# A two-layer transformer block on one core: a new order for the first stacks, query loads issued by SyncE, PSUM rings of three and four

## The edit

- The two rings of PSUM banks are three for ScalarE and four for VectorE, instead of four and three.
- The stacks of the first batch are copied in two halves by head pairs, each with its own semaphore; the first units wait for the first half, and those of the ninth slot for the second. `first_w` holds the columns of the projection in an order that puts each half's heads together. The high part is copied as soon as its cast is done; ScalarE casts the middle part and VectorE subtracts, straight from the PSUM bank, for q and k of batches 0 and 1.
- q and k of batch 1 are computed in the opening; its `parts` have buffers of their own.
- SyncE issues the query copies from the third stack on, and all the loads of circulants, biases, `raw_fc` and `raw_proj`, the last ones in slots 2 to 14. GpSimd keeps the key copies and the queries of the second stack.
- The maximum for int4 goes over the partitions by a transpose and a matmul instead of GpSimd's all-reduce.
- GpSimd normalises with two instructions of 128x512 instead of four of 128x128 with both operations.
- VectorE's memsets of `v_ones` stand ahead of its first statistics.

```diff
-ACT_BANKS, DVE_BANKS = 4, 3
+ACT_BANKS, DVE_BANKS = 3, 4
...
-    ("w", 0): {"absmax": 0.2, "hankel": 4.8, "int4": 7.9, "low_rank": 10.9, "circulants": 12.9, "bias_order": 12.9,
+    ("w", 0): {"absmax_row": 0.2, "absmax_all": 1.2, "int4": 2.9, "low_rank": 10.9, "circulants": 12.9, "bias_order": 12.9,
...
-    ("q", 1): {"q": 0.5, "k": 1.5, "v": 2.9},
+    ("q", 1): {"v": 2.9},
...
-                       for _t, _part, _after in (("q", 0, 0.1), ("q", 1, 0.6), ("q", 2, 1.1),
-                                                 ("k", 0, 1.6), ("k", 1, 2.2), ("k", 2, 2.7))}
+                       for _t, _part, _after in (("q", 0, 2.6), ("q", 1, 6.6), ("q", 2, 6.7),
+                                                 ("k", 0, 0.1), ("k", 1, 0.9), ("k", 2, 1.6))}
+SIDE_AT[LOADS[1]] |= {"load_q0": 0.8, "load_q1": 0.85, "load_q2": 0.87}
...
-START = [("q", "norm", 0), ("w", "weights_turned", 0), ("w", "weights_1", 0), ("w", "weights_2", 0),
-         ("w", "weights_3", 0), ("q", "scale", 0), ("q", "norm", 1), ("q", "turn", 0), ("q", "q", 0), ("q", "k", 0),
-         ("q", "v", 0), ("q", "scale", 1), ("q", "turn", 1)]
+START = [("q", "norm", 0), ("w", "weights_turned", 0), ("w", "weights_1", 0), ("q", "scale", 0), ("w", "weights_2", 0),
+         ("q", "turn", 0), ("w", "weights_3", 0), ("q", "norm", 1), ("q", "scale", 1), ("q", "q", 0), ("q", "k", 0),
+         ("q", "v", 0), ("q", "turn", 1), ("q", "q", 1), ("q", "k", 1)]
...
# SyncE
+        def first_rows(t, h, part):
+            for term, half in loads_of(t, part):
+                to, first = HALF * half + term * HEAD_DIM, HALF * half + HALF // 2 * h
+                yield ((q_stack if t == "q" else k_stack)[0][to:to + HEAD_DIM, PAIR_HALF * h:PAIR_HALF * (h + 1), :],
+                       parts[(t, 0)][first:first + HALF // 2, part, :])
...
+            def load_first_q(h, part):
+                if h == 0 and part == 0:
+                    sp.wait_ge(first_high["q"], 1)
+                elif h == 0 and part == 1:
+                    sp.wait_ge(act_read, ACT_AT[("q", "q", 0)] + 1)
+                elif h == 0:
+                    sp.wait_ge(low_ready[(0, "q")], 1)
+                for dst, src in first_rows("q", h, part):
+                    sp.dma_start(dst, src).then_inc(first_loaded[("q", h)], 16)
...
+            def load_q(chain, part, run):
+                number, n = LOADS.index((chain, run)), LOADS.index((chain, run)) % 2
+                l = 0 if chain == "q" else 1
+                if part == 0:
+                    sp.wait_ge(act_full, last_tile((number - 1) * PHASE_SLOTS - 1) + 1)
+                    sp.wait_ge(act_read, ACT_AT[(chain, "q", run)] + 1)
...
+                for term, half in loads_of("q", part):
...
+            for h in range(2):
+                for part in range(3):
+                    load_first_q(h, part)
+            for w, c in enumerate((wq_c, wk_c, wv_c, wo_c)):
...
             load_max_rows(0)
+            sp.wait_ge(doubled, 16 * 8)
+            for w in range(4):
...
                     if kind == "max":
                         load_max_rows(what)
+                    elif kind == "side" and what[1].startswith("load_q") and LOADS.index((what[0], what[2])) > 1:
+                        load_q(what[0], int(what[1][-1]), what[2])
+                load_late(s)
...
# GpSimd, normalise
-                for b in range(BLOCKS):
-                    last = pool.tensor_scalar(normed[k][:, b, :], x[:, b, :], mean_var[k][:, b, 0:1], rstd[k][:, b:b + 1],
-                                              ALU.subtract, ALU.mult)
-                last.then_inc(normed_ready[k], 1)
+                means = mean_var[k][:, :, 0:1].to_broadcast([P, BLOCKS, P])
+                scales = rstd[k][:].rearrange("p (b o) -> p b o", o=1).to_broadcast([P, BLOCKS, P])
+                pool.tensor_tensor(normed[k][:], x[:], means, ALU.subtract).then_inc(centred, 1)
+                runs_centred[0] += 1
+                pool.wait_ge(centred, runs_centred[0])
+                pool.tensor_tensor(normed[k][:], normed[k][:], scales, ALU.mult).then_inc(normed_ready[k], 1)
...
# TensorE
-                if slot % PHASE_SLOTS == 0 and u == 0 and k == 0:
-                    if slot == 0:
-                        pe.wait_ge(first_q_loaded, STACK_DONE)
+                if slot in (0, PHASE_SLOTS // 2) and u == 0 and k == 0:
+                    for t in "qk":
+                        pe.wait_ge(first_loaded[(t, slot // (PHASE_SLOTS // 2))], STACK_DONE)
...
# VectorE, opening
+            dve.wait_ge(act_full, ACT_AT[("q", "turn", 0)] + 1)
+            side("q", "scale", 1)
+            for n in range(2):
+                for t in "qk":
+                    dve.wait_ge(first_high[t], n + 1)
+                    dve.tensor_tensor(first_rest[t][:], act_bank(("q", t, n))[:], parts[(t, n)][:, 0, :], ALU.subtract
+                                      ).then_inc(rest_ready[(0, t)], 1)
+                    dve.wait_ge(act_read, ACT_AT[("q", t, n)] + 1)
+                    dve.tensor_tensor(parts[(t, n)][:, 2, :], first_rest[t][:], parts[(t, n)][:, 1, :], ALU.subtract
+                                      ).then_inc(low_ready[(0, t)], 1)
...
# ScalarE
+                    if number < 2:
+                        act.copy(split_parts[:, 0, :], bank[:]).then_inc(first_high[step], 1)
+                        act.wait_ge(rest_ready[(0, step)], number + 1)
+                        act.copy(split_parts[:, 1, :], first_rest[step][:]).then_inc(act_read, 1)
...
```

More of the change, by code:

```diff
@@ L286, in build_program @@
         wk = [sb(f"wk{l}", [P, P]) for l in range(2)]
+        first_w = {t: sb(f"first_w{t}", [P, P]) for t in "qk"}
         wv = [sb(f"wv{l}", [P, P]) for l in range(2)]
@@ L317, in build_program @@
         full = {t: sb(f"full_{t}", [P, TOKENS]) for t in "qk"}
-        rest, first_rest = sb("rest", [P, TOKENS]), sb("first_rest", [P, TOKENS])
-        parts = {t: sb(f"parts_{t}", [P, 3, TOKENS], BF16) for t in "qk"}
+        rest = sb("rest", [P, TOKENS])
+        first_rest = {t: sb(f"first_rest_{t}", [P, TOKENS]) for t in "qk"}
+        parts = {(t, n): sb(f"parts_{t}{n}", [P, 3, TOKENS], BF16) for t in "qk" for n in range(2)}
         heads_all_t = sb("heads_all_t", [P, TOKENS])
@@ L342, in build_program @@
         inverted = sem("inverted")
-        first_q_loaded = sem("first_q_loaded")
+        first_high = {t: sem("first_high_" + t) for t in "qk"}
+        first_loaded = {(t, h): sem(f"first_loaded_{t}{h}") for t in "qk" for h in range(2)}
+        second_q_loaded = sem("second_q_loaded")
         q_loaded, k_loaded = ([sem(f"{t}_loaded{n}") for n in range(2)] for t in "qk")
@@ L439, in load_max_rows @@
                                  max_rows[group % 2][16 * a:16 * a + 16, :]).then_inc(max_loaded[group % 2], 16)
-            for part in range(3):
-                load_first_q(part)
+            def load_q(chain, part, run):
[4 more added lines that the diff above has]
+                    sp.wait_ge(act_read, ACT_AT[(chain, "q", run)] + 1)
+                elif part == 1:
+                    sp.wait_ge(middle_ready[(l, "q")], run - 1 if chain == "q" else run + 1)
+                else:
+                    sp.wait_ge(low_ready[(l, "q")], run + 1)
+                for term, half in loads_of("q", part):
+                    first = HALF * half + term * HEAD_DIM
+                    sp.dma_start(q_stack[n][first:first + HEAD_DIM, :, :],
+                                 parts[("q", n)][HALF * half:HALF * half + HALF, part, :]).then_inc(q_loaded[n], 16)
@@ new lines, in load_late, with spread @@
+            def load_late(slot):
+                def spread(dst, src):
+                    sp.dma_start(dst, src.rearrange("(o n) -> o n", o=1).to_broadcast([P, P])).then_inc(late_loaded, 16)
+                if slot == 2:
+                    spread(linear_bias[:], ffn_bias)
+                    spread(out_bias[:], wo_b)
+                elif slot == 6:
+                    for b in range(BLOCKS):
+                        spread(v_bias[:, b * P:(b + 1) * P], wv_b)
+                elif slot == 10:
+                    sp.dma_start(raw_fc[:], w_fc.rearrange("(f p) c -> p f c", p=P)).then_inc(late_loaded, 16)
+                elif slot == 14:
+                    sp.dma_start(raw_proj[:], w_proj).then_inc(late_loaded, 16)
@@ new lines, in _ @@
+            for h in range(2):
+                for part in range(3):
+                    load_first_q(h, part)
+            for w, c in enumerate((wq_c, wk_c, wv_c, wo_c)):
+                twice = circ_ap[w:w + 1, :].rearrange("o (r n) -> o r n", r=2)
+                for r in range(2):
+                    sp.dma_start(twice[:, r, :], c.rearrange("(o n) -> o n", o=1)).then_inc(doubled, 16)
+            for k, b in enumerate((wq_b, wk_b)):
+                sp.dma_start(bias_rows[:, k, :], b.rearrange("(o n) -> o n", o=1)).then_inc(hankel_loaded, 16)
@@ L514, in normalise @@
                     pool.wait_ge(act_full, ACT_AT[turn[:2] + (run - 1,)] + 1)
```

(94 more changed lines are left out.)

88 lines of the change are left out of this document (45 added, 43 removed).

## The program it belongs to

```python
x = x + L0_attn(layernorm(x), ...)   # causal, scale 8 ** -0.5, effective q, k, v weights from products
x = x + L0_ffn(layernorm(x), ...)    # y @ int4(kernel) + bias + (y @ a) @ b ; int4 needs max(abs(kernel))
x = x + L1_attn(layernorm(x), ...)   # q, k, v, out by circulant matrices, with biases; not causal
x = x + L1_ffn(layernorm(x), ...)    # relu(x @ fc.T) ** 2 @ proj.T, then five spiking steps, counted
```

## Baseline

| | |
|---|---|
| median of three runs | 522.21 us |
| profiled execution, its own time | 527.24 us |
| its span | 525.4 us |
| mean granted TensorE clock | 0.886 of full speed |
| PE, DVE, ACT, POOL busy | 80%, 68%, 56%, 51% of the span |

### Its profile

The page is one execution under the profiler, slowest core; times in us unless marked ns, Lnnn a source line. Parts: engine busy times, 40 slices in busy tenths (PEclk is TensorE's granted clock), DMA queues, the critical chain, the costliest instruction groups (busy, mean ns, idle before and its releaser), DMA issues.

```text
span 525.4 us, 9614 instructions
## 1 busy us (share of the span) xinstructions
PE 418.6 (80%) x3621; PEld 175.4 (33%) x3621; DVE 357.1 (68%) x775; ACT 291.9 (56%) x610; POOL 268.9 (51%) x387
## 2 busy tenths in 40 slices
PE   4407979979996889799958988779989879888582
PEld 2203434545452433123524423122222312232241
DVE  3407567657775689796755588698887698955225
ACT  2200645756663467578647346576858666778220
POOL 6940595594479548702983249542791130306005
PEclk9755888988998799899998869798999999999865
DMA  3490143081018002900540004500180000000000
GB/s 89 67 108 19 51 92 43 2 113 32 2 37 108 2 2 47 96 2 2 84 41 2 2 1 84 59 2 2 28 95 1 2 2 21 2 1 2 20 1 20
DMA packets 18966, 18.23 MB, mean 35 GB/s; under 512 B 8376, under 2 KB 15752, under 8 KB 18920
## 3 DMA queue, kind: packets, MB, share of 16 engines
q0 software_dynamic: 9440, 13.04, 18.4%
q1 hardware_dynamic: 9480, 4.57, 4.4%
HBM read 3.59 MB, written 1.05 MB: 9 GB/s over the span
## 4 chain that ended last, share of the span: by engine, by line
PE 45%; DVE 18%; POOL 13%; DMA 9%; ACT 8%; issue 4%; SPq 1%; POOLq 0%; DVEq 0%; ACTq 0%
DVE row_max L920 13%; PE heads_bank L833 12%; PE bank_dve L769 8%; DMA q_stack<-max_rows 6%; PE bank_act L751 5%; ACT probs L1117 4%; PE bank_act L681 4%; POOL k_stack L525 4%; PE bank_act L717 3%; POOL q_stack L525 3%; DMA k_stack<-parts_k 2%; PE bank_act L703 2%; PE bank_act L648 2%; PE bank_dve L816 2%; PE bank_dve L653 2%
## 5 line engine op out<-in xcount | busy, mean ns | idle before, releaser
L920 DVE TENSOR_REDUCE row_max<-bank_dve 128x1 f32<-128x512 f32 (+2 forms) x448 | 268.8, 647 | 106.3 <-PE bank_dve L788 71.9
L1117 ACT ACTIVATE probs<-bank_act 128x512 f32<-128x512 f32 (+1 forms) x448 | 225.2, 575 | 116.3 <-PE bank_act L788 65.7
L769 PE MATMUL bank_dve<-k_stack,q_stack 48*128 48x512 bf16 (+3 forms) x512 | 160.1, 368 | 39.4 <-DVE row_max L920 18.6
L751 PE MATMUL bank_act<-q_stack,k_stack 50*128 50x512 bf16 (+3 forms) x512 | 140.5, 363 | 20.9 <-DMA q_stack<-max_rows 19.5
L833 PE MATMUL heads_bank<-probs,v_ones 128*18 128x512 f32 (+3 forms) x1024 | 122.9, 552 | 0.2 <-ACT probs L1117 0.2
L769 PEld LDWEIGHTS bank_dve<-k_stack,q_stack 48*128 48x128 bf16 x512 | 44.9, 97 | 178.0 <-DVE row_max L920 129.4
L788 PE MATMUL bank_act<-mask_kq,pick 64*128 64x128 bf16 (+1 forms) x512 | 55.2, 216 | 0.0
L788 PE MATMUL bank_dve<-mask_qk,pick 64*128 64x64 bf16 (+1 forms) x512 | 54.5, 218 | 0.0
L525 POOL DMA_DIRECT2D k_stack<-parts_k x96 | 53.5, 565 | 0.6 <-POOL parts_q L551 0.3
L751 PEld LDWEIGHTS bank_act<-q_stack,k_stack 50*128 50x128 bf16 x512 | 38.8, 97 | 40.8 <-DMA q_stack<-max_rows 21.3
L545 POOL TENSOR_TENSOR rest<-full_q,parts_q 128x512 f32<-128x512 f32 x8 | 9.2, 1154 | 79.0 <-ACT full_q L1157 44.5
(11 more groups left out here) (182 smaller groups left out, 435.2 us busy)
## 6 DMA issues: line engine op xcount, KB each, us to landing
k_stack<-parts_k POOLq DMA_DIRECT2D x96, 64.0 KB, 4.6
q_stack<-parts_q POOLq DMA_DIRECT2D x84, 64.0 KB, 3.6
x_normed<-in_L_attn_x_dram SPq DMA_DIRECT2D x4, 256.0 KB, 2.8
x_added<-in_L_attn_x_dram SPq DMA_DIRECT2D x4, 256.0 KB, 3.5
q_stack<-max_rows SPq DMA_DIRECT2D x64, 4.0 KB
out_dram<-result SPq DMA_DIRECT2D x4, 256.0 KB, 2.3
q_stack<-parts_q SPq DMA_DIRECT2D x12, 64.0 KB
v_bias<-in_L_attn_wv_b_dram POOLq DMA_DIRECT2D x4, 64.0 KB, 9.6
```

Source lines behind the costliest of these rows:

```text
L751: return pe.matmul(bank_of(("E", slot, t))[:, k * width:(k + 1) * width], k_stack[n][lo:lo + ROWS, pair, kb * P:(kb + 1) * P], q_stack[n][ ...
L769: return pe.matmul(bank_of(("M", slot, u))[:, k * width:(k + 1) * width], q_stack[n][lo:lo + MAX_ROW, pair, qb * P:(qb + 1) * P], k_stack[ ...
L920: dve.tensor_reduce(to, scores, AX_X, ALU.max).then_inc(dve_read, 1)
L1117: act.activation(probs[slot % P_RING][:, begin:begin + len(js) * width], act_bank(use)[:, 0:len(js) * width], ACT.Exp).then_inc(act_read, 1)
```

## Measured

New time over old: 0.972, so faster.

The changed kernel takes 508.37 us (503.81 to 509.77, four runs) against 522.86 us (521.07 to 529.52, four runs), a ratio of 0.972 with an interval of 0.964 to 0.980. The profiled execution of the changed kernel has a span of 507.9 us at a mean granted clock of 0.906, where the one before had 525.4 us at 0.886.

What follows compares the result with a forecast made beforehand. It took TensorE's waits as the limit, chiefly for the first stacks in the opening and for row_max. Opening -12, rings -3 and GpSimd's relief -1 took 522.2 to 506.2 us; predicted 506 us, range 497 to 516.

Steps and rivals of the forecast that it cites:

- The first half of the stacks: Opening: first scores need only 0.77 MB, so the first score runs near 26.5 us instead of 38.90; -12 us.
- The rest of the stack hides behind the first groups: After the first score: the second half is wanted only some 18 us later and hides; no cost counted.
- A fourth bank for VectorE: TensorE's PSUM rings: row_max waits of 18.6 us lose 6, ScalarE's ring of three gives back some 3; -3 us.
- GpSimd's relief: GpSimd hands six query stacks, each some 6.9 us to issue, to SyncE; little TensorE idle ends there; -1 us.
- The wait for the row maxima stays: TensorE's 19.5 us wait for row maxima is unchanged, since SyncE issues each query load behind a maximum.
- The feared case: ScalarE's ring +16 us, maxima delayed in SyncE's queue +24 at worst, half counted: 538 us; chance of slower 0.06.

Runs made afterwards that it cites:

- The new beginning: Changed kernel with rings of four and three, query copies of third to eighth stack on GpSimd and four-instruction norm put back: 517.24 us, ratio 0.984 to the kernel before.

## Review

### Why the prediction was right, and where it was wrong

The kernel became 2.8% faster, 508.4 us for a forecast of 506. **Two parts of about the same size made the gain. The new beginning, in which TensorE needs only half of the first stacks, takes 517.2 us alone (ratio 0.984 to the kernel before, or 1.6 points, a point being 1% of its time), with the first score at 28.5 us instead of 38.9. GpSimd's norm in two instructions instead of four takes that kernel on to 505.0 us (0.964), and the changed kernel without it takes 514.6 us (0.983 instead of 0.972): 1.0 to 2.0 points, which the forecast had put at nothing without a reason.** Against them stands the trade of PSUM banks (three for ScalarE and four for VectorE), which cost about a point and was forecast as a gain. That the sum came out so near was luck in part: the gain that was left out covered the loss that was taken for a gain.

- *The first half of the stacks, issued by 23.4 us, lets the first score run near 26.5 us instead of 38.9, and the end moves by 12 us.* Right in mechanism, a little too large: the first score came 10.6 us earlier, at 28.3 us. The issue began at 14.65 us (15.2 forecast), and by the mean spacing in its rows the twelfth copy was issued at 23.3 us on SyncE (14.65 + 12 x 0.72) and 23.4 us on GpSimd (16.80 + 12 x 0.55). What was mis-sized is the landing, 4.9 us and not 3. With the first units made to wait for both halves (and the copies of batch 1 held back in both kernels), the first score moved by 6.6 us and the time by 1.3 points, about 7 us, so the saving does reach the end.
- *The rest of the stack hides behind the first groups.* Right for the second half: TensorE waited for nothing in it. Wrong by omission for batch 1: its 24 copies now follow at once, fill the DMA engines (95% busy from 38 to 47 us), and the first row maxima, 8 KB, took 7.87 us to land. TensorE stood 8.4 us, and the lead of 10.6 us at the first score was 6.2 us at the first E tile. With those copies held until the maxima had landed, the maxima took 1.79 us, the wait fell to 3.0 us and the kernel took 501.6 us (ratio 0.961), 1.1 points less than the changed kernel. The Trainium skill says in DMA: Bandwidth & Descriptors, section "Issuing engines are not separate DMA queues", that transfers started by different engines run on the same 16 DMA engines and interleave; these two numbers, maxima from SyncE behind copies from GpSimd, agree.
- *A fourth bank for VectorE takes a third off the 18.6 us of waits for `row_max`, a ring of three for ScalarE gives back less: 3 us gained.* This step failed, in its sign. The wait did fall, to 7.0 us, but the wait for the split maxima rose from 1.1 to 16.9 us and that for `probs` before a tile of ScalarE's ring from 0.8 to 10.6. In each of four pairs of kernels that differ in the rings alone, three and four is the slower: by 1.3 points in the kernel before; by 1.1 in the new beginning with the query copies issued by SyncE; by 1.0 with the new norm added, which is the changed kernel beside itself with the rings of before; and by 0.4, within the noise, with the new norm and the queries on GpSimd. A wait ended by VectorE was counted as lack of banks, where it was lack of VectorE: in the kernel before, with the rings alone traded, the waits for `row_max` and for the split maxima sum to 19.1 us, and to 19.7 without the trade. TensorE has to come together with VectorE once in each group, whatever the number of banks.
- *GpSimd's relief is worth 1 us, as little of TensorE's idle time ends there.* The step failed on what it counted: it priced the copies that GpSimd gives away and left out that GpSimd's norm gets shorter. TensorE's waits for GpSimd's norms were only some 6 us in the kernel before, but the norm lies between VectorE's statistics and TensorE's transposes. On the chain of work that ended last, followed back from the last instruction, five norms stood with 15.0 us in the kernel of the new beginning alone, one of them with 3.13 us where TensorE's own wait for it was 2.70. Two tensor-tensor instructions of 1.04 us each in place of four tensor-scalar ones of 0.79 us left two norms with 4.2 us there. GpSimd's share of the chain does not say this: it was 13% in both kernels, and only the tiles by name show the norms going from it.
- *The wait for the row maxima stays, since SyncE issues each query load behind a maximum.* Wrong: behind the first maxima it fell from 18.9 to 4.6 us, and in the changed kernel with the query copies back on GpSimd at their old places it was 11.8 us. The likely reason, argued and not tried apart, is that a phase's 24 stack copies no longer stand together in front of a group's maxima; engine and places were always changed together. The move of the queries gained 1.2 points where the norm was the old one, and nothing measurable beside the new norm.
- *The feared case, maxima held up in SyncE's queue for 24 us and ScalarE's ring costing 16.* It came only in small. The queue held up the first maxima alone, by 1.0 us, and behind loads of circulants and biases, not of queries; the rings cost about 5 us (1.0 point). What SyncE did cost came elsewhere, at the end of the program.

Open: how the gains overlap. The parts added one by one give different sums by the order in which they are added, and the time of one kernel spreads by about 1% with the granted clock, so that shares below half a point are not settled. In the kernel of the new beginning the norm is worth 12 us by the medians and 8.8 by the two profiled spans at equal clock; on the chain the norms lost 10.8 us while copies took up part of their place, so the account is not closed to the microsecond.

### What to carry to other kernels

When a first wait is shortened, look at what starts right behind it: transfers with time to spare should be held until the small urgent one has landed, and loads that nobody needs yet should not stand in front of it in its queue; a semaphore wait of one line gave about 1% here. A wait for a ring's reader says little for another bank when producer and reader must meet at a later point anyway; look for that point first. For an engine off the list of waits, read which of its tiles stand on the chain that ended last before pricing a faster instruction at nothing; its share of the chain alone does not tell.

### What the runs showed of the hardware

- On GpSimd a tensor-scalar of 128x128 with two per-partition operands took 0.79 us, a tensor-tensor of 128x512 with broadcast operands 1.04 us: four times the elements for a third more time.
- With SyncE issuing the queries, the program ends later behind its last result. From the end of the last `result` to the end of the span it was 3.4 us in the two kernels with the old beginning, 4.4 us in the three with the new one and the queries on GpSimd, and 8.3 us in the six with the queries on SyncE (the changed one and five of the experiments). The store had landed 3.1 us after its issue at 499.70 us in the changed kernel, so 5.1 us of 507.9 lie behind it, where no instruction of the kernel is seen. The packets on SyncE's queue were 9,480, 11,948 and 17,132 in the three kinds. This is a correlation; what fills the time was not tried. The Trainium skill, in Runtime: NRT & Kernel Launch, section "The ~15µs preamble/postamble breakdown", lists a reset of the DMA rings among what follows a kernel, at about 2 us with its barrier; no run here shows that it is this.
- Two copies of 4 KB landed in 7.87 us while the DMA engines were 95% busy with larger copies, and in 1.79 us when these were held back.
- The time goes with the granted clock of the execution: the changed kernel took 503.81 us at a mean of 0.922 and 509.77 us at 0.906. At the same 0.904, two kernels that differ in the rings alone (queries on SyncE, norm in four instructions) took 509.68 and 510.11 us with four and three, and 514.35 us with three and four.
